# Flamingo layer on one core: z of tiles 2 to 15 transposed through a DRAM scratch and 32x32 block turns instead of on TensorE

### Which function is being tuned?

```python
x = x + tanh(g_xattn) * xattn(layernorm(x), ctx_1024, Wq, bq, Wk, bk, Wv, bv, Wo, bo)
z = layernorm(x)                                   # 2048 x 256
logits = z @ Wg.T + bg                             # 8 experts
top_gates, top_idx = top_k(logits, 2)
top_gates = softmax(top_gates)
h = gelu(einsum('nd,erd->enr', z, W1))             # 8 experts x 64
eout = 2.0 * einsum('enr,edr->ned', h, W2)
out = sum(top_gates * eout[top_idx])
x = x + tanh(g_ffn) * out
```

### Which lines change?

Tiles 0 and 1 stay with TensorE's transposes. For tiles 2 to 15 the normalized z (now four buffers of it, written four tiles ahead instead of two) is stored to a DRAM scratch in pieces of 64 features and read back, four rows to a partition; VectorE turns 32x32 blocks of it, ScalarE copies the high part and GpSimd subtracts the low part, both writing with a stride of four elements. The features of a chunk are now the even or the odd ones, so the transposes of z 0 and 1, of w1 and of wg read with a stride of two. The SyncE queue carries writes, reads and the stores of results in one order.

```diff
         ctx_flat = ctx_nat[:].rearrange("p n d -> p (n d)")
         hid = ctx_flat[:, 0:2 * ER].rearrange("p (b e r) -> p b e r", b=2, e=E)
-        zb = ctx_flat[:, 2 * ER:2 * ER + 2 * D].rearrange("p (b d) -> p b d", b=2)
+        ZB = 4
+        z_end = 2 * ER + ZB * D
+        zb = ctx_flat[:, 2 * ER:z_end].rearrange("p (b d) -> p b d", b=ZB)
+        z_blocks = ctx_flat[:, z_end:z_end + 2 * D].rearrange("p (t b j a) -> p t b a j", t=2, b=4, a=DC)
+        z_turned = ctx_flat[:, z_end + 2 * D:z_end + 4 * D].rearrange("p (t b a i) -> p t b a i", t=2, b=4, a=DC)
+        z_scratch = nc.dram_tensor("z_scratch", [TILES, 4, P, DC * 32], F32)
         def reuse(w):
...
         s_zve = sem("z_ve_ready"); s_zpow = sem("z_rstd_ready"); s_zneg = sem("z_negm_ready")
         s_zsh = sem("z_shift_ready")
+        s_zw = [sem(f"z_written_{b}") for b in range(2)]
+        s_zr = [sem(f"z_blocks_read_{b}") for b in range(2)]
+        s_zturn = sem("z_blocks_turned"); s_zT_low = sem("turned_zT_lo_ready")
         s_z = sem("z_ready"); s_zT = sem("z_transposed"); s_zT_hi = sem("zT_hi_ready")
         s_zT_lo = sem("zT_lo_ready")
         s_up = sem("up_product"); s_logit2 = sem("first_logits_ready"); s_logit = sem("last_logits_ready"); s_top = sem("top8_ready")
...
             half = slice(h * E // 2, (h + 1) * E // 2)
             units = hid[:, t % 2, half]
             return units, units, expert_gate[:, t % 2, half].unsqueeze(2).to_broadcast([P, E // 2, R])
+
+        def zT_part(w, t):
+
+            return w[:, t % 2].rearrange("p a (i b) -> p b a i", b=4)
+
+        def chunk_of_features(w, dc):
+
+            return w.rearrange("p (m a) -> p a m", a=DC)[:, dc]
         def weight_part(dst, w):
...
                 sp.dma_start(f32(pT_hi[REST:REST + OVER, FULL, :]), f32(pT_hi[STACKED:REST, FULL, :])
                              ).then_inc(s_stack, 16)
-            for t in range(0, TILES - 2, 2):
+            def write_z(t):
+
+                sp.wait_ge(s_z, t + 1)
+                sp.dma_start(z_scratch[t].rearrange("q p c -> p q c"), zb[:, t % ZB, :].rearrange("p (q c) -> p q c", q=4)
+                             ).then_inc(s_zw[t % 2], 16)
+
+            def read_z(t):
+
+                sp.wait_ge(s_zw[t % 2], 16 * (t // 2))
+                if t >= 4:
+                    sp.wait_ge(s_zturn, t - 3)
+                sp.dma_start(ctx_flat[:, z_end + t % 2 * D:z_end + (t % 2 + 1) * D],
+                             z_scratch[t].rearrange("q (i b) c -> (q i) (b c)", b=4)).then_inc(s_zr[t % 2], 16)
+
+            def store(t):
+
                 sp.wait_ge(s_final, t + 2)
                 sp.dma_start(out_rows[:, t * D:(t + 2) * D], X[:, t * D:(t + 2) * D]).then_inc(s_out, 16)
+
+            write_z(2)
+            for t in range(3, TILES):
+                write_z(t)
+                read_z(t - 1)
+                if t >= 8 and t % 2 == 0:
+                    store(t - 8)
+            read_z(TILES - 1)
+            for t in range(TILES - 8, TILES - 2, 2):
+                store(t)
             for t in range(TILES - 2, TILES):
                 sp.wait_ge(s_final, t + 1)
                 sp.dma_start(out_rows[:, t * D:(t + 1) * D], X[:, t * D:(t + 1) * D]).then_inc(s_out, 16)
...
                                    expert_gate[:, par, :].unsqueeze(2).to_broadcast([P, E, R]),
                                    ALU.mult).then_inc(s_gated, 1)
+            def zT_low(t):
+
+                pool.wait_ge(s_zT_hi, t + 1)
+                pool.tensor_tensor(zT_part(zT_lo, t), z_turned[:, t % 2], f32(zT_part(zT_hi, t)), ALU.subtract
+                                   ).then_inc(s_zT_low, 1)
+
+            zT_low(2)
             gate_hidden(0)
             gate_hidden(1)
+            zT_low(3)
             gate_hidden(2)
+            zT_low(4)
             z_moments(TILES - 2, TILES, 3)
-            for t in range(3, TILES - 2):
+            gate_hidden(3)
+            for t in range(4, TILES - 2):
+                zT_low(t + 1)
                 gate_hidden(t)
             for t in range(TILES - 2, TILES):
+                if t + 1 < TILES:
+                    zT_low(t + 1)
                 pool.wait_ge(s_gelu, t + 1)
                 pool.wait_ge(s_eg, t + 1)
                 pool.tensor_tensor(*gated_half(t, 0), ALU.mult).then_inc(s_gated, 1)
...
                 if w < 2:
                     pe.wait_ge(ld["w1"], 16)
                     for et in range(ET):
-                        mm = pe.transpose(bank[:, et * P:(et + 1) * P], w1[:, et, w * P:(w + 1) * P], ident[:])
+                        mm = pe.transpose(bank[:, et * P:(et + 1) * P], chunk_of_features(w1[:, et, :], w), ident[:])
                 elif w < 4:
                     pe.wait_ge(ld["w2"], 16 * DC)
                     for et in (2 * w - 4, 2 * w - 3):
...
                 else:
                     pe.wait_ge(ld["wg"], 32)
                     for dc in range(DC):
-                        mm = pe.transpose(bank[:, dc * E:(dc + 1) * E], wg[:, dc * P:(dc + 1) * P], ident[0:E, 0:E])
+                        mm = pe.transpose(bank[:, dc * E:(dc + 1) * E], chunk_of_features(wg[:], dc), ident[0:E, 0:E])
                 mm.then_inc(s_w_mm, 1)
             pe.wait_ge(s_kq_hi, 8)
...
                     transpose_xn(1)
             def transpose_z(t):
-                par = t % 2
                 pe.wait_ge(s_z, t + 1)
                 if t == 0:
                     pe.wait_ge(s_resid, GROUPS)
                 else:
                     pe.wait_ge(s_zT_lo, t)
                 for dc in range(DC):
-                    mm = pe.transpose(z_bank(t)[:, dc * P:(dc + 1) * P], zb[:, par, dc * P:(dc + 1) * P], ident[:])
+                    mm = pe.transpose(z_bank(t)[:, dc * P:(dc + 1) * P], chunk_of_features(zb[:, t, :], dc), ident[:])
                 mm.then_inc(s_zT, 1)
             last = TILES - 1
...
                 par = t % 2
                 pe.wait_ge(s_zT_hi, t + 1)
-                pe.wait_ge(s_zT_lo, t + 1)
                 if t < 2:
+                    pe.wait_ge(s_zT_lo, t + 1)
                     pe.wait_ge(s_copy, NP * GROUPS)
                 else:
+                    pe.wait_ge(s_zT_low, t - 1)
                     pe.wait_ge(s_gelu, t - 1)
                 for b in range(2):
                     for dc in range(DC):
...
                 if t == 0:
                     pe.wait_ge(s_x1, TILES)
                 elif t == last - 2:
-                    pe.wait_ge(s_zT_lo, TILES)
+                    pe.wait_ge(s_zT_lo, 2)
                 elif t == last - 1:
                     pe.wait_ge(s_final, last - 2)
                 else:
...
             weigh(GROUPS - 1, 0)
             weigh(GROUPS - 1, 1)
             weigh(GROUPS - 1, 2)
-            transpose_z(2)
             weigh(GROUPS - 1, 3)
             weigh(GROUPS - 1, 4)
             transpose_hidden(0)
             weigh(GROUPS - 1, 5)
-            transpose_z(3)
             up(2)
             weigh(GROUPS - 1, 6)
             up(3)
-            transpose_z(4)
             transpose_hidden(1)
             down(0)
             transpose_hidden(2)
             up(4)
             down(1)
-            transpose_z(5)
             transpose_hidden(3)
             down(2)
             for u in range(5, TILES - 2):
                 up(u)
-                transpose_z(u + 1)
                 transpose_hidden(u - 1)
                 down(u - 2)
-            transpose_z(last)
             up(last - 1)
             transpose_hidden(last - 2)
             up(last)
...
                 act.wait_ge(s_zsh, 1 if t < TILES - 6 else 2 if t < TILES - 2 else 3)
                 if t == 0:
                     act.wait_ge(s_pT_lo, NP * (GROUPS - 1))
+                if t >= ZB + 2:
+                    act.wait_ge(s_zw[t % 2], 16 * ((t - ZB) // 2))
+                elif t >= ZB:
+                    act.wait_ge(s_zT, t - ZB + 1)
+                act.activation(zb[:, t % ZB, :], tile_of(t), ACT.Identity, bias=z_shift[:, t:t + 1],
+                               scale=z_rstd[:, t:t + 1]).then_inc(s_z, 1)
+
+            def zT_high(t):
                 if t >= 2:
-                    act.wait_ge(s_zT, t - 1)
-                act.activation(zb[:, t % 2, :], tile_of(t), ACT.Identity, bias=z_shift[:, t:t + 1],
-                               scale=z_rstd[:, t:t + 1]).then_inc(s_z, 1)
-
-            def zT_high(t):
+                    act.wait_ge(s_zturn, t - 1)
+                    act.wait_ge(s_up, t - 1)
+                    act.activation(zT_part(zT_hi, t), z_turned[:, t % 2], ACT.Copy).then_inc(s_zT_hi, 1)
+                    return
                 act.wait_ge(s_zT, t + 1)
                 act.activation(zT_hi[:, t % 2].rearrange("p a d -> p (a d)"), z_bank(t), ACT.Copy
                                ).then_inc(s_zT_hi, 1)
...
                 pT_high(g - 1, NP - 1)
             g = GROUPS - 1
-            normalize_z(0)
-            normalize_z(1)
+            for t in range(ZB):
+                normalize_z(t)
```

(45 more changed lines are left out.)

### What does the profiler show before the change?

The page is one execution under the profiler, slowest core; times in us unless marked ns, Lnnn a source line. Parts: engine busy times, 40 slices in busy tenths (PEclk is TensorE's granted clock), DMA queues, the critical chain, the costliest instruction groups (busy, mean ns, idle before and its releaser), DMA issues.

```text
span 262.7 us, 5658 instructions
## 1 busy us (share of the span) xinstructions
PE 256.1 (97%) x2092; PEld 252.4 (96%) x2092; DVE 194.4 (74%) x472; ACT 152.0 (58%) x330; POOL 101.9 (39%) x138
## 2 busy tenths in 40 slices
PE   7899999999999999999999999999999999999995
PEld 6899999999999999999999999999998999999984
DVE  0886697897977985977788578668584596778783
ACT  3464635897566665574764664555694364555631
POOL 1021010473471373365176136238569052333220
PEclk9999999999999999999999999999999999999999
DMA  6770500100000000000000000000000011011112
GB/s 186 259 309 24 138 1 0 34 0 2 10 4 0 10 2 0 13 1 4 10 2 0 13 0 0 3 9 2 11 3 1 0 39 38 12 36 42 41 40 84
DMA packets 8131, 9.11 MB, mean 35 GB/s; under 512 B 3797, under 2 KB 6440, under 8 KB 7848
## 3 DMA queue, kind: packets, MB, share of 16 engines
q1 hardware_dynamic: 7560, 8.75, 10.1%
q10 hardware_dynamic: 544, 0.00, 0.1%
HBM read 5.98 MB, written 2.10 MB: 31 GB/s over the span
## 4 chain that ended last, share of the span: by engine, by line
PE 87%; DVE 3%; DMA 2%; ACT 2%; POOL 2%; issue 1%; SPq 1%; DVEq 0%; ACTq 0%; POOLq 0%
PE S L470 14%; PE S L472 13%; PE S L471 13%; PE A L470 11%; PE A L472 11%; PE A L471 10%; DMA ctx_nat<-in_ctx 2%; PE B L751 1%; PE T L720 1%; PE T L471 1%; PE T L470 1%; PE T L472 1%; PE T L572 1%; PE A L751 1%; POOL pT_lo L416 1%
## 5 line engine op out<-in xcount | busy, mean ns | idle before, releaser
L470 PE MATMUL S<-xnT_hi,KQ_hi 128*128 128x256 f32 (+1 forms) x208 | 59.0, 284 | 0.0
L472 PE MATMUL S<-xnT_hi,KQ_lo 128*128 128x256 f32 (+1 forms) x208 | 58.3, 280 | 0.0
L471 PE MATMUL S<-xnT_lo,KQ_hi 128*128 128x256 f32 (+1 forms) x208 | 58.2, 280 | 0.0
L470 PE MATMUL A<-VO_hi,pT_hi 128*128 128x258 f32 x192 | 55.4, 288 | 0.0
L472 PE MATMUL A<-VO_hi,pT_lo 128*128 128x258 f32 x192 | 54.5, 284 | 0.0
L471 PE MATMUL A<-VO_lo,pT_hi 128*128 128x258 f32 x192 | 54.3, 283 | 0.0
L416 POOL TENSOR_TENSOR pT_lo<-ctx_nat,pT_hi 128x512 fp32r<-128x512 f32 (+1 forms) x28 | 33.8, 1213 | 48.2 <-ACT pT_hi L957 48.1
L416 POOL TENSOR_TENSOR pT_lo<-sT_odd,pT_hi 128x512 fp32r<-128x512 f32 (+1 forms) x28 | 33.9, 1214 | 37.3 <-ACT pT_hi L957 37.2
L470 PEld LDWEIGHTS S<-xnT_hi,KQ_hi 128*128 128x128 f32 (+1 forms) x208 | 38.3, 184 | 0.5 <-issue 0.5
L471 PEld LDWEIGHTS S<-xnT_lo,KQ_hi 128*128 128x128 f32 (+1 forms) x208 | 38.3, 184 | 0.0
L472 PEld LDWEIGHTS S<-xnT_hi,KQ_lo 128*128 128x128 f32 (+1 forms) x208 | 38.3, 184 | 0.0
(11 more groups left out here) (198 smaller groups left out, 644.5 us busy)
## 6 DMA issues: line engine op xcount, KB each, us to landing
X<-in_x SPq DMA_DIRECT2D x2, 1024.0 KB, 10.6
out<-X SPq DMA_DIRECT2D x7, 256.0 KB, 2.0
ctx_nat<-in_ctx SPq DMA_DIRECT2D x2, 512.0 KB, 5.5
ctx_nat<-in_ctx SPq DMA_DIRECT2D x2, 256.0 KB, 3.6
w_kv<-in_L_ffn_W SPq DMA_DIRECT2D x1, 512.0 KB, 3.9
w_out<-in_L_ffn_W SPq DMA_DIRECT2D x2, 256.0 KB, 4.9
pT_lo<-pT_hi SPq DMA_DIRECT2D x8, 63.0 KB
wq<-in_L_xattn_Wq SPq DMA_DIRECT2D x1, 256.0 KB, 4.5
```

The lines of the kernel that those rows point to most:

```text
L470: pe.matmul(dst, lhs_hi, rhs_hi, start=first, stop=False)
L471: pe.matmul(dst, lhs_hi, rhs_lo, start=False, stop=False)
L472: return pe.matmul(dst, lhs_lo, rhs_hi, start=False, stop=last)
```

### How long did it take before?

| what | value |
|---|---|
| median of 3 runs | 264.77 us (264.73 to 264.82) |
| the profiled execution | 264.53 us |
| its span | 262.7 us |
| TensorE busy, of the span | 256.1 us (97%) |
| VectorE busy | 194.4 us (74%) |
| ScalarE busy | 152.0 us (58%) |
| GpSimd busy | 101.9 us (39%) |
| TensorE share of the chain that ended last | 87% |
| store of two tiles, 256 KB, issue to landing | 2.0 us |
| store of one tile, 128 KB, issue to landing | 1.7 us |

### What happened to the run time?

Run time went up by 0.56%.

The changed kernel took 266.19 us (median of 6 runs, 265.88 to 266.69) against 264.75 us before: a ratio of 1.0056, 95% interval 1.0043 to 1.0068. It is slower by 1.4 us; 263.9 us had been forecast.

A forecast was written before the change was run, and what follows sets the result against it. TensorE was taken as the bound from 213 us to the end of the steady feed-forward. From 264.77 us, 1.4 us net was won by removed pairs against the late start and 0.5 us lost to lateness: 263.9 us, range 262.7 to 266.3.

The forecast's parts named there:

- the late start of 1.5 us: Start of the feed-forward: ScalarE's two extra normalizations (about 0.7 us) and GpSimd's zT_low(2) (some 0.8 us) delay the first hidden transpose.
- the way to a slower kernel that had been named: VectorE's steady part: a strided turn of 0.9 us makes its cycle 3.63 us; about 266.7 us in all; slower given 0.25.
- Of the 14 pairs 13 lie behind it: 1.5 - 2.9 = -1.4 us.: TensorE from the first hidden transpose on: 13 removed transpose pairs save 2.9 us against a start 1.5 us later.
- some lateness, 0.05 us a tile over ten tiles, adds 0.5 us: Steady part: reads issued after the next tile's normalization arrive just as VectorE wants them; slight lateness adds 0.5 us.

### Why was the prediction wrong?

**Main cause.** Taking 14 pairs of transposes from TensorE was worth 3.08 us, as forecast, but the waits and costs added were 4.8 us (0.26 of it a difference of the two executions), so the kernel became slower. About 2.5 us arose where the feed-forward starts, 1.5 us in the steady part, 0.2 us from strided weight loads and 0.3 us behind the last instruction. The largest single piece is the start; the largest that one edit removes is the place of the reads in the DMA queue: with each read issued ahead of the next tile's write the kernel took 265.17 us instead of 266.19. With only the first gating put ahead of the subtraction it took 265.52 us. No run put the two together; if the gains add up, an estimate from these two, the kernel would take about 264.5 us, close to the 264.75 us of before.

How far the changed kernel lags behind the one before tells where forecast and measurement part. From 185 us to the routing of tile 5 it was to fall back by 0.8 us (the late start of 1.5 us less three pairs) and fell back by 1.6. From there to the routing of tile 14 it was to win 1.7 us (ten pairs less 0.5 us of lateness) and won 0.7. The 0.5 us ahead of 185 us (half of it the difference of the two executions) and the 0.3 us at the end were not in the sum.

**What was right.** TensorE was the bound, and a steady tile does fall from 3.52 us to as little as 3.30 us. The block turn cost what the subtraction had cost (0.44 us against 0.42), so the way to a slower kernel that had been named, a turn of 0.9 us, did not come true; VectorE's busy time in the steady stretch from 213 to 249 us went from 27.82 to 28.41 us only. ScalarE's extra normalizations and GpSimd's subtraction did delay the first hidden transpose, forecast at 1.5 us: it came 1.82 us late, 0.48 of it from ahead of this stretch. The normalizations alone, added to the kernel before, cost 0.46 us (265.22 us); putting the first gating ahead of the subtraction gave the changed kernel 0.67 us back.

**The step that failed first: "Of the 14 pairs 13 lie behind it: 1.5 - 2.9 = -1.4 us."** It took the late start to be over with the first hidden transpose, and counted every pair behind it as won. From the routing of tile 2 to that of tile 5 another 0.94 us of waits were added, though two pairs were saved there. Three of them can be read from TensorE's starts. up(4) began 0.4 us late, right behind the low part of z of tile 4, which GpSimd makes behind a gating. up(5) began 0.16 us late, right behind the low part of tile 5, which in turn stood behind ScalarE's high part (GpSimd had been idle for 1.52 us). down(2) began 0.43 us behind the transpose ahead of it (0.29 before, 0.03 in a steady tile), as VectorE, which adds the down product to x, had not yet emptied the buffer. With the round trip through DRAM left out these waits remained (up to tile 5 that kernel had lost 1.83 us, the changed one 2.10), so they belong to the new order of work between ScalarE, VectorE and GpSimd. No run took each of them away by itself; that part is read from the traces.

**The term that was mis-sized: "some lateness, 0.05 us a tile over ten tiles, adds 0.5 us".** The mechanism was seen, its size was not: late reads cost 1.0 us. Without the round trip the stretch from tile 5 to tile 14 won 1.77 us on the kernel before, with it 0.72. A mean of 0.05 us a tile hides that reads with next to no margin are late by jumps: VectorE's turn waited 0.53 us for one and 0.37 us for another, and its fixed order passed that on through the gates and GpSimd to TensorE. About 0.4 us of the first was a pause of the queue between a write and the read behind it, whose cause stays open. The other 0.4 us of the steady part remain without the round trip, and no run shows what they are. The prediction also took the place of the reads as given: a transfer takes 2.0 to 2.2 us as a rule, and yet a steady read was issued 3.8 to 4.4 us behind its own write, since it stood behind the next tile's write. The Trainium skill, page "DMA: Bandwidth & Descriptors", section on the anatomy of one DMA, fits a fixed cost of about 2.0 us and a part that grows with the bytes to transfers issued by GpSimd; by that fit 128 KB would take 2.3 us, an estimate. The transfers here are SyncE's, and the trace has 2.0 for the writes and 2.2 for the reads.

**What was left out.** TensorE's transposes of w1, wg and of the first z read with a stride of two, and their weight loads took 207 ns instead of 140. That costs 0.2 us ahead of 185 us; with contiguous reads it was gone. And the span's end moved 0.32 us away from the last instruction of VectorE, for a reason that stays open: neither six semaphores and a scratch tensor, declared and unused, nor the scratch transfers did it.

### What carries over to other kernels?

Work taken from the engine that bounds is worth its time only where the others' fixed orders still deliver: follow the new order tile by tile through the start of a stage, until two periods in a row are alike, before any saving is counted. In one DMA queue that serves a round trip, ask for each read what stands ahead of it; here the read behind the next tile's write cost 1.0 us, and right behind its own write nothing. A subtraction of 0.86 us put ahead of a gating that the bound engine already awaited delayed that engine by 0.84 us.

### What did the runs show of the hardware?

- A transpose on TensorE whose stationary operand is float32 read with a stride of two elements loads its weights in 207 ns instead of 140 (141 again when only the stride was undone), and the matmul takes 283 ns instead of 272. The Trainium skill, page "SBUF — State Buffer", in its note on cachelines, has 16-byte lines and puts the free stride at four float32 elements; here a stride of two was not free, and the measurement decides.
- VectorE turned a 128x256 float32 tile in 32x32 blocks in 0.43 to 0.45 us. ScalarE's copy of the high part took 0.66 us from the turned tile with a stride of four elements at its output, against 0.38 us from TensorE's bank without one; which of the two changes costs it was not tried apart.
- Two tiny instructions of VectorE with two SBUF inputs took 0.92 and 1.33 us (0.14 and 0.22 us elsewhere) while GpSimd ran its subtractions from 198.02 to 200.57 us; the second ended as those did. The timeline of VectorE in the changed kernel shows it. It lay off the path here. The Trainium skill, page "SBUF — State Buffer", section "Terms", says that VectorE and GpSimd take turns at one pair of ports, held for a whole instruction, and that the loser waits in full. The trace agrees for these two, and for one more at 238.23 us, which took 0.43 us and ended with a subtraction. It does not for another GpSimd instruction, a power of 128x4 values from 200.99 to 202.03 us by the profile, which is rough on GpSimd's spans: three of VectorE's with two SBUF inputs began in it and took 0.17 to 0.18 us.

```profile
198.42 0.92 DVE L1445 TENSOR_TENSOR top_diff<-top 128x1 f32<-128x1 f32 x1
199.26 1.33 DVE L1452 SCALAR_TENSOR_TENSOR top_gate<-half_signs,top_tanh,halves 128x2 f32<-128x2 f32 x1
```
